# A six-layer local-attention kernel: new instruction order on all engines, split mask product, two roundings moved to VectorE

## The diff under test

The weights' rounded copies of layers 1 to 5 (30 of 128x512) and the rows' of units 2 to 23 (22 of 128x128) go from ScalarE to VectorE. The mask is added as two products of 64 columns each, issued by a step of its own before the waits for queries and keys. The FFN's last product, the reciprocal of the softmax, the adds and the copies by halves become separate steps, and the loop bodies of TensorE, VectorE, ScalarE and GpSimd list their steps in another order. The rows of the second sequence are placed ahead of TensorE's and ScalarE's loops, and `finish` of the last four units comes at the ends of the loops. In the diff, removed lines of the loop bodies are left out, and so are the new loops of ScalarE and GpSimd.

```diff
+            def mask(n):
+
+                wait(pe, W.centred, n)
+                for p in range(2):
+                    mm(p_s[64 * p:64 * p + 64, :], ident_b[:, 64 * p:64 * p + 64], wmask[:, n // CPU % TPB, :],
+                       start=True, stop=False, skip_group_check=True)
+
             def scores(n):
 
                 u, slot = n // CPU, n % RING_V
@@ -411,8 +416,6 @@
                 wait(pe, W.kt_out, n + 1)
                 if t:
                     wait(pe, W.halo_out, CPU * (u // TPB) + n % CPU + 1)
-                wait(pe, W.centred, n)
-                mm(p_s[:], ident_b[:], wmask[:, t, :], start=True, stop=False, skip_group_check=True)
...
-            def ffn_out(u):
-
-                wait(pe, W.v_out, turns["v"])
-                wait(pe, W.x_next, 2 * turns["out"])
-                turns["out"] += 1
-                for k, w in enumerate(FCH):
-                    wait(pe, gate_done[k], u + 1)
-                    ins = mm(p_v[:, 0:TILE], w2[0:w, (u // NT) % 2, k, :], hid[0:w, k, :],
-                             start=(k == 0), stop=(k == len(FCH) - 1))
-                ins.then_inc(W.w2_done, 1)
+            def ffn_out(u, c):
+
+                w = FCH[c]
+                if c == 0:
+                    wait(pe, W.v_out, turns["v"])
+                    wait(pe, W.x_next, 2 * turns["out"])
+                    turns["out"] += 1
+                wait(pe, gate_done[c], u + 1)
+                ins = mm(p_v[:, 0:TILE], w2[0:w, (u // NT) % 2, c, :], hid[0:w, c, :],
+                         start=(c == 0), stop=(c == len(FCH) - 1))
+                if c == len(FCH) - 1:
+                    ins.then_inc(W.w2_done, 1)
...
+            first_rows(1)
+            for i in range(UNITS + 13):
+                for u in at(i, 2):
                     probs_transposed(CPU * u)
+                for u in at(i, 3):
+                    centred_rows(u)
+                for u in at(i, 1):
                     transposes(CPU * u, 1)
                     project_high(CPU * u, 2)
                     project_low(CPU * u, 2)
+                for u in at(i, 0):
+                    project_high(CPU * u, 1)
+                    project_low(CPU * u, 1)
+                for u in at(i, 1):
                     transposes(CPU * u, 0)
+                for u in at(i, 0):
+                    project_high(CPU * u, 0)
+                    project_low(CPU * u, 0)
+                for u in at(i, 2):
                     attend(CPU * u)
+                for u in at(i, 1):
+                    mask(CPU * u)
+                    scores(CPU * u)
+                for u in at(i, 2):
+                    probs_transposed(CPU * u + 1)
+                for u in at(i, 3):
+                    rows_back(u)
+                for u in at(i, 1):
                     project_high(CPU * u + 1, 2)
+                    transposes(CPU * u + 1, 1)
                     project_low(CPU * u + 1, 2)
+                for u in at(i, 0):
+                    project_high(CPU * u + 1, 1)
+                for u in at(i, 1):
+                    transposes(CPU * u + 1, 0)
+                for u in at(i, 0):
+                    project_low(CPU * u + 1, 1)
+                for u in at(i, 3):
+                    hidden(u, 1)
+                for u in last_units(i, 13):
                     finish(u)
+                for u in at(i, 2):
                     attend(CPU * u + 1)
+                for u in at(i, 1):
+                    mask(CPU * u + 1)
+                    scores(CPU * u + 1)
+                for u in at(i, 0):
+                    project_high(CPU * u + 1, 0)
+                for u in at(i, 3):
                     hidden(u, 0)
+                    hidden(u, 2)
+                for u in at(i, 0):
+                    project_low(CPU * u + 1, 0)
+                for u in at(i, 2):
                     out_projection(u, 0)
                     out_projection(u, 1)
+                for u in at(i, 3):
+                    ffn_out(u, 0)
+                    ffn_out(u, 1)
+                    ffn_out(u, 2)
...
+            def later_rows_high(u):
+
+                _, b, t = where(u)
+                if u >= TPB:
+                    wait(dve, W.x_first, 2 * B)
+                    wait(dve, W.x_next, 2 * (u - NT + 1))
+                    v.tensor_copy(xs_hi[:, u % NT, :], shifted(X, b, t)).then_inc(W.xs_hi_ready, 1)
+
+            def next_weights_high(u, k):
+
+                layer = u // NT + 1
+                for c in next_chunks(u)[k:k + 1]:
+                    cols = chunk_cols(c)
+                    wait(dve, W.wload, 16 * layer)
+                    wait(dve, W.q_done, NT * CPU * (layer - 1))
+                    wait(dve, W.k_done, NT * CPU * (layer - 1))
+                    wait(dve, W.v_done, NT * CPU * (layer - 1))
+                    v.tensor_copy(w_hi[:, layer % 2, cols], raw[:, cols]).then_inc(W.w_hi_ready, 1)
...
+            for i in range(UNITS + 44):
+                for u in at(i, 1):
                     root(CPU * u, 5, 6)
+                for u in at(i, 2):
+                    next_weights_high(u, 0)
+                for u in last_units(i, 44):
+                    finish(u)
+                for u in at(i, 1):
                     root(CPU * u, 6, 7)
+                for u in at(i, 2):
+                    softmax_inverse(CPU * u)
+                for u in at(i, 1):
+                    root(CPU * u, 7, 8)
+                    rotate_cos(CPU * u + 1, 1)
+                    root(CPU * u, 8, ROOT)
+                    rotate_sin(CPU * u + 1, 1)
+                for u in at(i, 2):
+                    softmax_top(CPU * u + 1)
+                for u in at(i, 1):
+                    norms(CPU * u + 1, 1)
+                for u in at(i, 2):
                     softmax_centre(CPU * u + 1)
+                for u in at(i, 4):
+                    gate(u, 1)
+                    gate(u, 0)
                     gate(u, 2)
+                for u in at(i, 1):
+                    rotate_sin(CPU * u + 1, 0)
+                for u in at(i, 3):
+                    add_attention(u, 0)
+                    add_attention(u, 1)
+                for u in at(i, 4):
+                    add_ffn(u, 1)
+                    add_ffn(u, 0)
+                for u in at(i, 1):
+                    norms(CPU * u + 1, 0)
+                for u in at(i, 0):
+                    later_rows_high(u)
+                for u in at(i, 1, 2):
+                    root(CPU * u + 1, 0, 1)
+                for u in at(i, 3):
+                    variance(u)
+                for u in at(i, 0):
+                    split_later_rows(u)
+                for u in at(i, 1, 2):
+                    root(CPU * u + 1, 1, 2)
+                for u in at(i, 1):
                     rotate_cos(CPU * u + 1, 0)
+                for u in at(i, 1, 2):
+                    root(CPU * u + 1, 2, 3)
+                for u in at(i, 2):
                     softmax_total(CPU * u + 1)
+                for u in at(i, 1, 2):
+                    root(CPU * u + 1, 3, 4)
+                for u in at(i, 2):
+                    softmax_inverse(CPU * u + 1)
+                for u in at(i, 1, 2):
+                    root(CPU * u + 1, 4, 6)
+                for u in at(i, 2):
+                    next_weights_high(u, 1)
+                for u in at(i, 1, 2):
+                    root(CPU * u + 1, 6, 7)
+                for u in at(i, 0):
+                    norms(CPU * u, 1)
+                for u in at(i, 1, 2):
+                    root(CPU * u + 1, 7, 8)
+                for u in at(i, 0):
+                    rotate_cos(CPU * u, 1)
+                for u in at(i, 1, 2):
+                    root(CPU * u + 1, 8, ROOT)
+                for u in at(i, 0):
+                    norms(CPU * u, 0)
+                    rotate_sin(CPU * u, 1)
+                    root(CPU * u, 0, 1)
+                for u in at(i, 1):
                     softmax_top(CPU * u)
+                for u in at(i, 3):
+                    normalise(u)
+                for u in at(i, 0):
+                    root(CPU * u, 1, 2)
+                for u in at(i, 1):
                     softmax_centre(CPU * u)
+                for u in at(i, 0):
+                    root(CPU * u, 2, 3)
+                    rotate_sin(CPU * u, 0)
+                    root(CPU * u, 3, 4)
+                    rotate_cos(CPU * u, 0)
+                    root(CPU * u, 4, 5)
+                for u in at(i, 1):
                     softmax_total(CPU * u)
...
-            def split_next_weights(u):
-
-                for c in next_chunks(u):
-                    split_weights(u // NT + 1, c)
-
...
```

More of the change, by code:

```diff
@@ L233, in shifted, with half @@
             return src[:, b, TILE * t:TILE * t + TILE]
[L235 to L239, removed]
+        def half(e, first, width):
+            return slice(64 * e, 64 * e + 64), slice(first + e, first + e + width)
         @block.sync
@@ L520, in finish @@
                 wait(pe, W.fin_add, k)
```

(210 more changed lines are left out.)

80 lines of the change are left out of this document (1 added, 79 removed).

## What the kernel has to compute

```python
# x: (16, 256, 128); first one causal attention block, then DEPTH = 6 layers of attention and FFN
x = x + _L0_attn_ref(_layernorm(x, axis=-1), ...)
y = _layernorm(x, axis=-1)
h = y
for i in range(6):
    h = attn_layer(shift_tokens(h), Wqkv[i], q_scale[i], k_scale[i], Wo[i]) + h
    h = ffn_layer(shift_tokens(h), ln_g[i], ln_b[i], W1[i], b1[i], W2[i], b2[i]) + h
x = x + h
# attn_layer: q, k, v of 16 heads x 64; l2norm(q) * q_scale, l2norm(k) * k_scale; rotary with scales;
#   softmax(8 q k^T) over a window of 32 keys and the 32 before it, masked; times v; times Wo
# ffn_layer: layer norm; W1 (128 x 682); a * gelu(gate); W2 (341 x 128)
```

## Baseline

| | us |
|---|---|
| measured, median of 3 (lowest to highest) | 487.56 (487.53 to 516.67) |
| span of the profiled execution, slowest core | 485.4 |
| spans of the 8 cores | 482.9 to 485.4 |
| PE busy | 448.8 (92%) |
| VectorE (DVE) busy | 432.7 (89%) |
| ScalarE (ACT) busy | 399.4 (82%) |
| GpSimd (POOL) busy | 327.5 (67%) |
| mean granted TensorE clock, 8 cores | 0.983 to 0.989 |

### Profiler output for the unedited kernel

How to read it: one execution, slowest core, us unless ns; L and a number is a source line. 1 busy time by engine, 2 the same in 40 slices (tenths; PEclk the granted TensorE clock), 3 DMA queues, 4 the chain that set the end, 5 groups by cost and what they waited for, 6 DMA issues and landing times.

```text
span 485.4 us, 14593 instructions; the slowest of 8 cores (482.9 to 485.4 us)
## 1 busy us (share of the span) xinstructions
PE 448.8 (92%) x5158; PEld 367.6 (76%) x5158; DVE 432.7 (89%) x1238; ACT 399.4 (82%) x775; POOL 327.5 (67%) x299
## 2 busy tenths in 40 slices
PE   9847779999999999999999999999999999999975
PEld 7735668788788778778788778778878877878873
DVE  3789999999999999999999999999999999999744
ACT  3626769989899889999989999989899888888851
POOL 5467786885886875877876867867868775576300
PEclk9989999999999999999999999999999999999988
DMA  6632100271100360100351100450110410110100
GB/s 179 171 100 77 45 18 19 61 215 33 46 18 18 84 194 29 48 18 18 108 172 28 47 22 13 127 168 14 46 34 2 131 35 1 46 34 3 51 7 12
DMA packets 20403, 30.21 MB, mean 62 GB/s; under 512 B 2158, under 2 KB 12396, under 8 KB 19692
## 3 DMA queue, kind: packets, MB, share of 16 engines
q1 hardware_dynamic: 19532, 27.70, 19.5%
q10 hardware_dynamic: 800, 1.57, 1.2%
HBM read 18.00 MB, written 0.26 MB: 38 GB/s over the span
## 4 chain that ended last, share of the span: by engine, by line
PE 32%; DVE 29%; POOL 17%; issue 13%; ACT 6%; DMA 1%; DVEq 1%; SPq 0%; POOLq 0%; ACTq 0%
POOL rotated L1149 10%; POOL rotated L1137 6%; PE bank L451 5%; PE bank L421 5%; PE bank L380 4%; DVE turned L710 4%; DVE ssq L715 4%; DVE rotated L698 3%; PE bank L402 3%; PE bank L381 3%; PE bank L387 3%; DVE total L768 3%; ACT squares L968 2%; PE bank L433 2%; DVE hid L795 2%
## 5 line engine op out<-in xcount | busy, mean ns | idle before, releaser
L1149 POOL TENSOR_TENSOR rotated<-rotated,root_y 128x512 f32<-128x512 f32 x96 | 99.3, 1045 | 105.5 <-DVE root_y L612 101.7
L1137 POOL TENSOR_TENSOR rotated<-rotated,turned 128x512 f32<-128x512 f32 x96 | 123.1, 1283 | 0.7 <-DVE rotated L698 0.2
L968 ACT ACTIVATE squares<-bank 128x512 f32<-128x512 f32 x96 | 56.7, 594 | 26.9 <-PE bank L387 26.8
L380 PE MATMUL bank<-w_lo,xs_hi 128*128 128x512 f32 x144 | 65.9, 457 | 6.5 <-DVE rotated L698 5.6
L402 PE MATMUL bank<-ident,rotated 128*128 128x128 f32 x384 | 59.4, 280 | 10.0 <-POOL rotated L1149 9.9
L698 DVE TENSOR_TENSOR rotated<-bank,tab 128x512 f32<-128x512 f32 x96 | 65.6, 683 | 1.4 <-ACT squares L968 0.5
L890 ACT ACTIVATE pt<-bank 64x512 f32<-64x512 f32 x96 | 56.9, 592 | 11.2 <-PE bank L433 8.9
L710 DVE TENSOR_TENSOR turned<-bank,tab 128x512 f32<-128x512 f32 x96 | 63.3, 680 | 1.0 <-issue 0.5
L715 DVE TENSOR_REDUCE ssq<-squares 128x8 f32<-128x512 f32 x96 | 62.9, 676 | 0.0
L402 PEld LDWEIGHTS bank<-ident,rotated 128*128 128x128 f32 x384 | 42.9, 141 | 25.8 <-POOL rotated L1149 22.8
L451 PEld LDWEIGHTS bank<-pt,vring 128*64 128x64 f32 x1536 | 51.0, 137 | 14.2 <-issue 11.8
(11 more groups left out here) (116 smaller groups left out, 876.0 us busy)
## 6 DMA issues: line engine op xcount, KB each, us to landing
vring<-vring SPq DMA_DIRECT2D x48, 192.0 KB, 2.5
raw<-in_wqkv SPq DMA_DIRECT2D x5, 1536.0 KB, 8.6
wo<-in_wo SPq DMA_DIRECT2D x6, 512.0 KB, 6.2
w<-in_w SPq DMA_DIRECT2D x6, 341.0 KB
raw<-in_wqkv ACTq DMA_DIRECT2D x2, 768.0 KB, 9.1
vring<-vring SPq DMA_DIRECT2D x24, 64.0 KB, 2.3
qks<-in_qks SPq DMA_DIRECT2D x6, 128.0 KB, 3.3
w<-in_w SPq DMA_DIRECT2D x6, 128.0 KB
```

The costliest lines, as they stand in the source:

```text
L380: mm(dst[:], xh, w_lo[:, buf, cols], start=True, stop=False)
L1137: gp.tensor_tensor(x, x, turned[:, n % 2, s, :], ALU.add).then_inc((W.add_q, W.add_k)[s], 1)
L1149: gp.tensor_tensor(x, x, root_y[:, n % 2, HPC * s:HPC * s + HPC].unsqueeze(2).to_broadcast([128, HPC, DH]), ALU.mult).then_inc((W.norm_q, ...
```

## On the chip

Change in run time: +15.4%.

The changed kernel takes 562.6 us against 487.5 us, 15.4% more: ratio 1.1539, 95% interval 1.1509 to 1.1569. The forecast was 490 us, 479 to 502. One execution of the kernel before took 516.7 us, in a slower state that this chip shows now and then, and is not in the ratio.

The account below looks back on a forecast made before the run. The prediction took VectorE's work to bound the middle of the span, with TensorE also nearly full. It summed 487.6 + 18 - 15 + 2 + 3 - 5 to about 490 us, 8 times in 10 between 479 and 502.

Parts of the forecast that it names:

- VectorE is full in the middle: Middle of the span: only work bounds the kernel, VectorE busy 66.3 of 70 us, about 18.1 us for each of 24 units.
- Other work between the root's steps gives back 15 us: VectorE's inverse root: work between dependent steps removes about 33 ns idle each, 0.6 us a unit, 15 us in all.
- The copies cost 18 us: Copies moved to VectorE: 22 row copies at 0.2 us and 30 weight copies at 0.45 us add 18 us.
- Two mask products cost TensorE about 2 us: Mask as two products on TensorE: between 0 and 18 us more, partly spent where it would wait; taken as 2 us.
- The end costs 2 us more: Kernel's end: four last steps from X to the sum, 1.7 us each, follow each other partly overlapped, 2 us more.
- ScalarE's relief gives back 5 us in the ramps: Where VectorE starts and drains: less ScalarE latency gives back some 5 us.
- the longer way into the loop costs 1 us: Start of the kernel: the way into the loop becomes longer and costs 1 us.
- The strongest other side: Copies run near twice as fast as counted and the new order fills idle ramps: near 478 us; faster by over 2% 0.15.

## Review

### Why the prediction was wrong

**The main cause.** The change spread the nine steps of each inverse root over VectorE's loop, and so under GpSimd's instructions. There a step that reads two operands from SBUF, or combines one operand from SBUF with constants and writes SBUF, stood still until the GpSimd instruction was done. Of the 448 root steps 167 stood so (26 before); their lengths beyond 0.175 us add up to 112 us (6 before). With the last seven of the nine steps of each root replaced by as many reciprocals, none of which lasted over 0.27 us under GpSimd, and every other part of the change kept, the kernel took 485.5 us, against 562.6 changed and 487.5 before.

**"VectorE is full in the middle": right.** It stayed so: 68.5 to 69.1 of 70 us busy after. The span less VectorE's busy time is 52.7 us before and 43.9 us after, 53.6 us with the copies back on ScalarE, 58.8 us with the root's steps gathered in bursts again and 42.4 us with reciprocals. The spans of these five differ by up to 78 us and this rest by up to 16 us, so the time mostly follows VectorE's busy time. With VectorE's old order put back alone (802.7 us) it does not: there VectorE waited.

**"Other work between the root's steps gives back 15 us": the step that failed.** The idle time came back about as forecast: before the root's steps and the reciprocals it fell from 16.5 to 2.8 us, 13.7 us. But the forecast put the cost of moving the steps at nothing: it took their length as fixed, 175 ns wherever they stand. In place of that zero, the lengths grew by 106 us (from 6 to 112 us beyond 0.175 us a step). The 175 ns had been measured where GpSimd was idle, as the longest wait of the trace before says (us in total, times, longest):

```profile
POOL rotated L1149 <- DVE root_y L612: 101.7, 48, 3.1
```

The same trace had the price in it too, in a mean and in single steps:

```profile
L732 DVE TENSOR_SCALAR ssq<-ssq 128x16 f32<-128x16 f32 x48 | 10.9, 228 | 2.2
38.10 1.22 DVE L601 TENSOR_SCALAR root_y<-ssq 128x16 int32<-128x16 int32 x1
```

L732 is the root's first step. It took 228 ns in the mean, because 23 of its 48 runs started under GpSimd's work and lasted 0.27 to 0.52 us; the ones that did not start so took 0.16 us. Gathering the steps in bursts again in the changed kernel brought 23.8 us.

**"The copies cost 18 us": right.** 30 x 414 ns for the weights and 22 x 228 ns for the rows are 17.4 us, where 450 and 200 ns were estimated, and with both back on ScalarE the kernel was 19.1 us faster (543.5 us).

**"Two mask products cost TensorE about 2 us": the size about right, without effect.** In the changed kernel, where the group has two products a chunk:

```profile
L408 PE MATMUL bank<-wmask,ident_b 128*64 128x512 bf16 x96 | 20.7, 380 | 0.8 <-DVE probs L769 0.8
```

Each of the two takes 380 ns, but together they keep TensorE busy 431 ns a chunk (20.7 us over 48) against 378 ns for one of 128 columns: they overlap, and cost 2.5 us in all. VectorE set the pace.

**"The end costs 2 us more": roughly right.** The end of the kernel is four times a step from X, the rows of the last layer, to a sum. The four last sums follow one another 1.2 us apart (changed kernel, timeline of VectorE; the first overlaps the last unit's end):

```profile
555.56 0.73 DVE L813 SCALAR_TENSOR_TENSOR X<-bank,vecs,Y 64x128 f32<-64x128 f32 x2 [0.96 <-PE bank L512]
556.28 0.29 DVE L844 TENSOR_TENSOR x_tok<-x_tok,bank 128x128 f32<-128x128 f32 x1
557.48 0.29 DVE L844 TENSOR_TENSOR x_tok<-x_tok,bank 128x128 f32<-128x128 f32 x1 [0.90 <-PE bank L530]
558.66 0.29 DVE L844 TENSOR_TENSOR x_tok<-x_tok,bank 128x128 f32<-128x128 f32 x1 [0.90 <-PE bank L530]
559.86 0.29 DVE L844 TENSOR_TENSOR x_tok<-x_tok,bank 128x128 f32<-128x128 f32 x1 [0.90 <-PE bank L530]
```

From the start of the last X (555.56) to the start of the last sum it is 4.3 us, against 1.44 us before: 2.9 us more.

**"ScalarE's relief gives back 5 us in the ramps", "the longer way into the loop costs 1 us": the first not seen, the second too small.** ScalarE was 20.7 us less busy, but the loop's first square sum came on VectorE at 30.13 us instead of 27.66 us, after a wait of 2.69 us for ScalarE: the way into the loop is 2.5 us longer.

**The strongest other side was looked for on the wrong side of the sum.** The forecast named faster copies and fuller ramps, both of which would make the kernel faster; a price that depends on what another engine does at the same moment was not among the rivals. It gave a chance of 0.23 to slower by over 2%, without a mechanism for it.

What stays open: how the 75 us divide between the steps' standing and what the orders of the other engines gain or lose. The parts don't simply add up. With reciprocals the weight copies grew from 414 to 920 ns and the steps themselves to 254 ns, and yet the kernel was 0.5% below the one before. With the steps gathered, their lengths beyond 0.175 us fell from 112 to 35 us, and yet it took 538.8 us, 51 us above the one before.

### What to carry to other kernels

Before small VectorE instructions on SBUF are moved, look on the timeline at what GpSimd does at the old place and at the new one: here a step of 0.17 us came to take up to 1.27 us. Where a burst keeps GpSimd waiting, that wait may be what keeps the burst short, and idle time of 33 ns a step is cheap beside it. If steps must lie beside GpSimd's work, give those places to kinds that ran undisturbed here: reductions, reciprocals, products with an operand in PSUM.

### What the runs showed of the hardware

- Which VectorE instructions stood under a GpSimd tensor_tensor of 1.04 to 1.28 us: tensor_tensor and scalar_tensor_tensor with both inputs in SBUF, and tensor_scalar (fp32 and int32) and cast from SBUF to SBUF, of one input and also with 17 columns (500 ns in the mean where the kernel before has 176).
- Which did not: reductions from SBUF (0.68 us), products and sums with an operand in PSUM (0.68 us for 128x512), reciprocals (211 of 350 started under GpSimd, the longest took 0.27 us). A reciprocal of 128x17 took 254 ns, where the undisturbed multiply of that size took 175 ns: the slower kind was the faster choice.
- A step that stood ended about 0.03 us after GpSimd's instruction, however small the step is. Where the two started within 0.01 us of each other, it was GpSimd that grew: ten of its 36 subtractions for the weights took 1.54 to 1.56 us beside a 0.41 us weight copy, where the median is 1.27 us. GpSimd's sums of the rotary products kept their length (1277 ns in the mean after, 1283 ns before).
- Two 64-column products of 512 columns each keep TensorE busy 431 ns where one alone is shown with 380 ns.
